# Band reads moved behind the next iteration's start, distant-offset products moved ahead of the logit blocks

### Which function is being tuned?

```python
OFFSETS = sorted(set(range(33)) | {48, 64, 96, 128, 192, 256, 384, 512, 768, 1024, 1536})
qs = jnp.einsum('bhnd,od->bhno', q, scale_embed)
for i, o in enumerate(OFFSETS):
    qk = jnp.einsum('bhnd,bhnd->bhn', q, _shift(k, o))
    lg = qk * inv * (1.0 + qs[..., i]) + pos_bias[i][None, :, None]
    lg = jnp.where(pos[None, None, :] >= o, lg, NEG)
    logits.append(lg)
p = jax.nn.softmax(jnp.stack(logits, axis=-1), axis=-1)
for i, o in enumerate(OFFSETS):
    out = out + p[..., i][..., None] * _shift(v, o)
```

### Which lines change?

Three moves, with no arithmetic changed. The six band reads leave `stage_A` and are issued at the head of `stage_B1` of the same tile, in the next iteration. The five products and reductions of the far offsets go from the end of `stage_A` to its start. The three reads of `psp_img` in `stage_B2` are issued by ScalarE (AQ) where they were issued by SyncE (SQ), and name the probability writes among their waits.

```diff
@@ stage_A, after the loads of qsl, pbmb and qtb
+        red = ew_red.get(qt - 1)
+        mul = None
+        for sl, dlt in EWS:
+            tile = qt + dlt
+            mul = S("vector", lambda e, _k=ktr[:, (tile % RING) * 1024:((tile % RING) + 1) * 1024]:
+                    e.tensor_tensor(scr[:], qtb[:], _k, ALU.mult),
+                    (qtb_ev[qt], ring_ld[tile], red), ("VS", 1))
+            red = S("vector", lambda e, _o=bandx[:, (sl - 41) * 16:(sl - 40) * 16]:
+                    e.tensor_reduce(_o, scr[:].rearrange("p (hh d) -> p hh d", hh=16),
+                                    mybir.AxisListType.X, ALU.add), (mul,), ("VS", 1))
+        ew_lastmul[qt] = mul
+        ew_red[qt] = red
@@ stage_A, in the loop over the quarters
                     rw_tok[(qt, rwidx)] = rw
-                    if gi == 0:
-                        bsrc = bass.AP(t[f"rimg{gi}"], roff, [[8 * w + 16, 128], [1, 33 * 8]])
-                        bdst = bass.AP(band[slot][:].tensor, half * 8, [[CW, 128], [16, 33], [1, 8]])
-                    else:
-                        bsrc = bass.AP(t[f"rimg{gi}"], roff, [[8 * w + 16, 128], [8 * ds, ns], [1, 8]])
-                        bdst = bass.AP(band[slot][:].tensor, sb_ * 16 + half * 8, [[CW, 128], [16, ns], [1, 8]])
-                    brd_tok[(qt, rwidx)] = S("scalar", lambda e, _o=bdst, _i=bsrc: e.dma_start(out=_o, in_=_i),
-                                             (rw, band_used.get(qt - 2)), ("AQ", 16), batch=("brd", qt))
                     rwidx += 1
         last_gen[qt] = gen_mm[(qt, NGEN4 - 1)]
-        red = ew_red.get(qt - 1)
...
-        ew_red[qt] = red
 
     def stage_B1(qt):
         slot = qt % 2
-        brd = [brd_tok[(qt, i)] for i in range(2 * NG)]
+        brd = []
+        rwidx = 0
+        for gi, (w0o, w, sb_, ns, ds) in enumerate(GROUPS):
+            for half in range(2):
+                roff = ((qt % 2) * 2 + half) * 128 * (8 * w + 8)
...
+                brd.append(S("scalar", lambda e, _o=dst, _i=src: e.dma_start(out=_o, in_=_i),
+                             (rw_tok[(qt, rwidx)], band_used.get(qt - 2)), ("AQ", 16), batch=("brd", qt)))
+                brd_tok[(qt, rwidx)] = brd[-1]
+                rwidx += 1
@@ stage_B2
-            rd = S("sync", lambda e, _o=dst, _i=src: e.dma_start(out=_o, in_=_i),
-                   (pv_tok.get((qt - 1, 7)),), ("SQ", 16), batch=("pr", qt))
+            rd = S("scalar", lambda e, _o=dst, _i=src: e.dma_start(out=_o, in_=_i),
+                   (psp_wr[qt], pv_tok.get((qt - 1, 7))), ("AQ", 16), batch=("pr", qt))
```

More of the change, by code:

```diff
@@ L583, in stage_A @@
-        ew_lastmul[qt] = mul
-        ew_red[qt] = red
     def stage_B1(qt):
         slot = qt % 2
-        brd = [brd_tok[(qt, i)] for i in range(2 * NG)]
+        brd = []
[3 more added lines that the diff above has]
+                roff = ((qt % 2) * 2 + half) * 128 * (8 * w + 8)
+                if gi == 0:
+                    src = bass.AP(t[f"rimg{gi}"], roff, [[8 * w + 16, 128], [1, 33 * 8]])
+                    dst = bass.AP(band[slot][:].tensor, half * 8, [[CW, 128], [16, 33], [1, 8]])
+                else:
+                    src = bass.AP(t[f"rimg{gi}"], roff, [[8 * w + 16, 128], [8 * ds, ns], [1, 8]])
+                    dst = bass.AP(band[slot][:].tensor, sb_ * 16 + half * 8, [[CW, 128], [16, ns], [1, 8]])
+                brd.append(S("scalar", lambda e, _o=dst, _i=src: e.dma_start(out=_o, in_=_i),
+                             (rw_tok[(qt, rwidx)], band_used.get(qt - 2)), ("AQ", 16), batch=("brd", qt)))
+                brd_tok[(qt, rwidx)] = brd[-1]
+                rwidx += 1
```

### What does the profiler show before the change?

How to read it: one execution, slowest core, us unless ns; L and a number is a source line. 1 busy time by engine, 2 the same in 40 slices (tenths; PEclk the granted TensorE clock), 3 DMA queues, 4 the chain that set the end, 5 groups by cost and what they waited for, 6 DMA issues and landing times.

```text
span 3398.7 us, 18553 instructions; the slowest of 8 cores (3387.6 to 3398.7 us)
## 1 busy us (share of the span) xinstructions
PE 800.3 (24%) x4872; PEld 380.3 (11%) x4872; DVE 1052.2 (31%) x1142; ACT 864.2 (25%) x952; POOL 322.9 (9%) x267
## 2 busy tenths in 40 slices
PE   0258665564100111011100111001101171000340
PEld 0123222222000000000000000000000030000220
DVE  1410110000234433444344434443444214223224
ACT  1533221121222222222312232223222133002333
POOL 1100000000010110111011101110111200120000
PEclk9999996686555555555555555555555585555675
DMA  2321112332322212221222122221121313101123
GB/s 76 105 44 19 13 17 52 57 61 74 81 43 54 55 48 41 54 54 44 41 55 54 47 42 50 54 59 48 37 54 43 96 38 124 47 5 51 44 75 123
DMA packets 396198, 184.98 MB, mean 54 GB/s; under 512 B 342880, under 2 KB 354160, under 8 KB 396096
## 3 DMA queue, kind: packets, MB, share of 16 engines
q1 hardware_dynamic: 154480, 107.70, 9.8%
q10 hardware_dynamic: 198784, 43.46, 6.9%
q0 software_dynamic: 42832, 32.64, 5.6%
HBM read 111.73 MB, written 78.32 MB: 56 GB/s over the span
## 4 chain that ended last, share of the span: by engine, by line
DMA 36%; ACT 18%; DVE 17%; PE 17%; issue 8%; SPq 1%; ACTq 1%; POOL 1%; DVEq 1%; POOLq 0%
DMA band<-rimg 8%; PE kqps L325 7%; DMA rimg<-rbuf 7%; ACT rbuf L539 7%; DVE rbuf L538 3%; DMA psp_img<-Pb 3%; DVE bandx L581 3%; PE pvps L476 3%; DMA qtok<-qts 2%; DVE scr L578 2%; PE genps L523 2%; DMA q_img<-qtmp 2%; DMA xt<-xs 2%; PE opps L751 2%; PE fps L898 2%
## 5 line engine op out<-in xcount | busy, mean ns | idle before, releaser
L523 PE MATMUL genps<-kfm,qsl 64*128 64x160 f16 (+2 forms) x768 | 90.7, 339 | 1448.5 <-DMA band<-rimg 863.7
L538 DVE CAST rbuf<-genps 128x640 f16<-128x640 f32 (+2 forms) x96 | 332.0, 3458 | 305.1 <-PE genps L527 150.8
L325 PE MATMUL kqps<-y1fm,wcol 128*128 128x512 f16 x1408 | 370.2, 419 | 53.5 <-ACT qtmp L367 31.1
L539 ACT CAST rbuf<-genps 128x640 f16<-128x640 f32 (+2 forms) x96 | 332.1, 3459 | 105.3 <-PE genps L523 51.9
L481 ACT ACTIVATE outfl<-pvps,bvifg 64x128 f16<-64x128 f32 x128 | 46.3, 362 | 771.4 <-PE pvpsB L476 770.6
L523 PEld LDWEIGHTS genps<-kfm,qsl 64*128 64x128 f16 x768 | 42.1, 118 | 1511.0 <-issue 1511.0
L489 DVE TENSOR_TENSOR outfl<-outfl,accTb 128x128 f16<-128x128 f16 x128 | 28.8, 225 | 586.9 <-ACT outfl L484 581.1
L325 PEld LDWEIGHTS kqps<-y1fm,wcol 128*128 128x128 f16 x1408 | 143.8, 106 | 235.4 <-issue 118.2
L661 POOL TENSOR_TENSOR acch<-vtok,Pb 128x1024 f16<-128x1024 f16 x16 | 34.7, 2170 | 1360.3 <-DMA pspsb<-psp_img 1352.4
L476 PE MATMUL pvps<-pspsb,vtok 128*64 128x128 f16 x384 | 111.5, 411 | 163.3 <-DMA psp_img<-Pb 134.5
L598 ACT ACTIVATE t2b<-t2b 128x736 f32<-128x736 f32 x16 | 13.1, 816 | 425.5 <-DVE t2b L595 425.5
(11 more groups left out here) (122 smaller groups left out, 1492.2 us busy)
## 6 DMA issues: line engine op xcount, KB each, us to landing
pspsb<-psp_img SPq DMA_DIRECT2D x48, 512.0 KB, 4.9
x1r<-x_img ACTq DMA_DIRECT2D x32, 512.0 KB, 3.3
xt<-xs POOLq DMA_DIRECT2D x28, 512.0 KB, 4.0
rimg<-rbuf SPq DMA_DIRECT2D x32, 416.0 KB, 2.5
rimg<-rbuf SPq DMA_DIRECT2D x32, 384.0 KB, 2.6
rimg<-rbuf SPq DMA_DIRECT2D x32, 320.0 KB, 2.3
xres<-xs ACTq DMA_DIRECT2D x16, 512.0 KB, 3.7
x_img<-x1t SPq DMA_DIRECT2D x16, 512.0 KB, 2.6
```

The source lines that it names most:

```text
L325: e.matmul(_o, _s, _m, start=_st, stop=_sp),
L523: e.matmul(_o, _s, _m, start=True, stop=True, tile_position=_tp), waits, ("TS", 1))
L538: cpf = (lambda e, _o=pout, _i=pin: e.tensor_copy(_o, _i)) if eng == "vector" else \
L539: (lambda e, _o=pout, _i=pin: e.copy(_o, _i))
```

### How long did it take before?

| what | before |
|---|---|
| time, median of 2 runs | 3395.42 us (3393.57 to 3397.26) |
| profiled execution: time, span of its slowest core | 3400.26 us, 3398.7 us |
| PE busy | 800.3 us (24%) |
| DVE busy | 1052.2 us (31%) |
| ACT busy | 864.2 us (25%) |
| POOL busy | 322.9 us (9%) |
| chain that ended last, largest shares | DMA 36%, ACT 18%, DVE 17%, PE 17%, issue 8% |
| in it: DMA band<-rimg, DMA rimg<-rbuf | 8%, 7% |
| granted TensorE clock, mean of this core | 0.613 |

### What was expected?

A chain of waits, not an engine, was taken to bound attention; serial steps sum to 91.4 to 92 us an iteration, 20 less than before, about 310 us over 16, giving 3085 us, 8 times in 10 between 3010 and 3180.

### Faster or slower?

Change in run time: -9.4%.

| what | before | after |
|---|---|---|
| time, median | 3397.52 us (10 runs) | 3070.92 us (11 runs) |
| ratio of after to before, 95% interval | | 0.9065 (0.9034 to 0.9096) |
| profiled execution, span of its slowest core | 3398.7 us | 3063.7 us |
| attention iteration, mean of 15 (from the first to the last softmax product) | 110.3 us | 89.9 us |
| DVE, ACT, PE busy | 1052.2, 864.2, 800.3 us | 1062.7, 866.2, 806.9 us |

The kernel is 9.3% faster. The ratios come from executions in the faster of the program's two states alone and are not quotients of the medians. The engines do the same work; what shrank is the waiting. The mean iterations come from the starts of the product of band and scales: 960.3 to 2614.6 us before, 949.9 to 2298.5 us after. 20.4 us less in each of 16 iterations is 326 us, which is the whole difference of the medians.

A forecast was written before the change was run, and what follows sets the result against it.

The forecast's parts named there:

- TensorE waited for band reads: Attention loop: TensorE idle 485.7 us in nine iterations, 54 us each, until band reads land; the wait was to fall.
- far offsets' products in front: Start of the attention iteration, before the first copy: 12 us, hiding the wait for the probability writes.
- first copy with its scale part: Attention iteration, after the far offsets' products: the first copy and its scale part take 4 us.
- writes, five copies, value evictions: Loop over quarters: first write, five more copy and write pairs, about a microsecond of value evictions; 36 us.
- GpSimd's operations from the last write on: After the loop: GpSimd's six operations start only at the last write and take 14 us.
- transpose: After GpSimd's operations: 5.4 us, which the band reads now wait for as they count SQ behind it.
- six band reads together: Before the softmax: six reads together estimated at 9 us; one alone takes 4.17 us, most of it fixed.
- softmax and next loads: End of the iteration, after the band reads: softmax and the next loads take 11 us.
- in the shadow of the write: Loop over quarters: matmuls and value products run during the 2.9 us write, adding nothing to the sum.
- five GpSimd operations: After the last write: five of GpSimd's six operations were put at 2.1 to 2.6 us.
- the burst: Band reads before the softmax: strongest way of no gain, 29 us instead of 9, ending at 3395 us.
- hide the wait for the probability writes: Before the first copy: the far offsets' products, 12 us, were said to cover this wait.

### Why was the prediction right?

**The main cause, and its number.** TensorE waited for band reads whose data it does not use. Its matmuls of queries and keys, done in twelve quarters a tile, name the load of the queries, but the wait is for the whole count of ScalarE's DMA semaphore, and each band read issued in the loop raised that count: 485.7 us of idle TensorE in nine iterations. The kernel before with nothing changed but that wait, asked for once per tile, has a ratio of 0.9151 (0.9128 to 0.9175); the whole change has 0.9065 (0.9034 to 0.9096). With the reads put back in the loop of the kernel after, the ratio went to 0.961 (0.9586 to 0.9635) and the wait to 533.5 us in 900 us of the stage, about nine iterations.

**The sum, step by step.** The prediction added the steps of one iteration after the change and came to 91.4 to 92 us; one iteration of the kernel after, from the first copy of a tile to the next tile's (1501.05 to 1592.37), is 91.32 us, and is split here in the same way. The mean of 15 is 89.9 us.

| step | predicted us | measured us |
|---|---|---|
| far offsets' products in front | 12 | 11.2 |
| first copy with its scale part | 4 | 4.0 |
| writes, five copies, value evictions | 36 | 39.7 |
| GpSimd's operations from the last write on | 14 | 15.1 |
| transpose | 5.4 | 4.15 |
| six band reads together | 9 | 10.4 |
| softmax and next loads | 11 | 6.7 |

So the total is right partly by luck: two errors cancel. The loop (here the line of writes, copies and evictions) was 3.7 us too short in the sum. Single writes explain 1.6 us of it: the fourth took 4.04 us in this iteration and the sixth 3.32, where 2.9 was put down for each; why they take longer now no run here tells. Most of the rest is work that the sum left out or called hidden. The second pair of copies has a scale part too, 0.97 us. And the products, which the prediction put "in the shadow of the write", are on the chain at the third write: from VectorE's copy the chain goes through TensorE (at 1519.15) and ScalarE's evictions to the next copy at 1522.87, 3.9 us where a write of 2.9 was in the sum. The softmax was 4.3 us too long. The 11 us of the sum are near what this stretch took before, 10.0 us (1725.26 to 1735.22, the next tile's first matmul), but it did not stay so long: its first product took 2.65 us beside GpSimd and takes 0.93 us alone, and from the exponential to the next tile's first matmul it is 4.7 us now and was 6.1.

Two smaller points. The forecast of the time, 3085 us, was 14 us above the 3070.92 us measured, since it counted 310 us for 16 iterations and they brought 326 us. And the prediction reads 2.1 to 2.6 us for five GpSimd operations from its rows, which show 2.65 us for the two additions and nothing for the products; in the iteration after, the six took 1.90 to 2.94 us.

**The path was right.** That the gain in the loop (27.3 us, 71.1 to 43.8) would be partly given back was the core of the sum, and 6.6 us are: 40.9 us outside the loop became 47.5. (The loop is counted here from a tile's first copy to the landing of its last write.) Before, GpSimd's work ran beside VectorE's far products. Now the band reads count the transpose behind it, so GpSimd, transpose and reads are in series. That the burst would not take 29 us, which would have cancelled the gain, is also borne out: 10.4 us.

**What the prediction did not separate.** It took the three moves as one. Singly they are very uneven. Moving the band reads alone gives 0.9722, three tenths of the gain, since the value products then still wait for every logit write, and GpSimd for the reads of the probabilities. That the value products can run in the shadow of the write, as the prediction had it, needs the move of the probability reads too. The move of the probability reads to ScalarE's semaphore is worth the other seven tenths when it is used with the first: undone alone, it takes the ratio from 0.9065 back to 0.9724. With the band reads left in the loop, the other two moves give 0.961. So the three together bring more (9.3%) than these two parts do by themselves (2.8% and 3.9%). The far products' place shows no gain (0.9722 and 0.9724 without and with it, 0.8991 and 0.9065 likewise, the intervals overlapping both times), so the prediction's remark that in front they hide the wait for the probability writes is true and of no value: at the end they hide behind GpSimd about as well.

**The move was not needed for its effect.** With the band reads in the loop and TensorE's two waits asked for once per tile, beside the other two moves, the kernel took 2966.07 us, ratio 0.8749, better than the change by 3% of the time before. So the reads' new place has no worth of its own: it puts 10.4 us in front of the softmax, where in the loop they add 6.3 us. What paid is that TensorE stopped waiting for them.

### What carries over to other kernels?

When a wait is for the running count of a shared DMA semaphore, look in the trace for an engine that is released by a transfer it does not read; an in-order engine needs such a wait only once per tile, and dropping the repeats here gave 8.5% with one line. Before moving transfers out of a loop, add up what they will stand behind in the new place: here 15 us of GpSimd and the transpose that follows.

The Trainium skill, DMA: Bandwidth & Descriptors, section Why a DMA increments its semaphore by 16 and not by 1, advises "One semaphore per in-flight slot, not one per stream", for the sake of correct waits; the runs here show a price in time of the shared count, and separate semaphores were not tried.

One such wait is left. In every kernel here GpSimd's first operation of a tile waits, by the count of SyncE's semaphore, for a write or a read that it does not use. In the kernel after (start us, duration us, and in brackets the idle time before and what ended it):

```profile
1545.03 2.93 POOL L667 TENSOR_TENSOR acch<-vtok,Pb 128x1024 f16<-128x1024 f16 x1 [75.63 <-DMA rimg<-rbuf]
```

Its probabilities were done at 1489.4 us, 55.6 us earlier, and the transpose that it names had landed before them. Its 15 us, the transpose and the band reads stand in series behind the last write for that wait. That they could run beside the loop is an argument from these rows; no run took the wait away.

### What did the runs show of the hardware?

Six band reads issued back to back held up the issuing engine. In the loop of the kernel before each band read took ScalarE 0.37 to 0.43 us to issue; in the burst after, the second and third of six took 3.23 and 3.37 us, and the six 8.75 us in all, in one iteration of the kernel after (from 1564.20). The reads of 66 KB landed in a median of 5.9 us, against 4.0 before.

The same VectorE operation can take longer while GpSimd works. The product of band and scales took a median of 2648 ns over the 16 iterations before, and 925 ns after. The timelines of VectorE and of GpSimd in the kernel before (start us, duration us, and in brackets the idle time before and what ended it):

```profile
1725.26 2.65 DVE L591 TENSOR_TENSOR t2b<-band,qsb 128x736 f32<-128x736 f16 x1
```

```profile
1725.00 2.13 POOL L680 TENSOR_TENSOR acch<-acch,pvv 128x1024 f16<-128x1024 f16 x1 [2.02 <-DVE pvv L676]
```

The product began 0.26 us after GpSimd's operation, which ended at 1727.13, and itself ended 0.78 us later. In the kernel after it comes when GpSimd is done:

```profile
L597 DVE TENSOR_TENSOR t2b<-band,qsb x16: 924/925/926, 949.9 to 2298.5; 128x736 f32<-128x736 f16 x16
```

The Trainium skill, SBUF — State Buffer, section SBUF: two separate sides, says that VectorE and GpSimd share a pair of ports under an "exclusive lock", and that the second to start blocks until the first is done, where the VectorE operation has two inputs in SBUF and GpSimd reads SBUF as well. By that rule the product waits for GpSimd's end and then runs, and the trace agrees, with 2.65 us beside it and 0.93 us alone. The reductions of the far products, with one input, took 1.22 us beside GpSimd before and alone after.

The granted clock in the attention stage was 0.50, the lower level of 1.2 GHz, before (1300 to 2300 us) and after (1200 to 2100 us); the denser loop did not raise it. The run means of 0.61 before and 0.62 after differ since this stage is now a smaller part of the whole.
